# Other places for the first blocks of x, and its two read-backs issued inside the loop of layer 0

## What was changed

Blocks 0 to 3 go to places 1 to 4 in place of 0, 1, 3, 4. Block 4 still goes to place 0, which nothing has used before it, so its load has no wait; blocks 5, 6 and 7 go to places 1, 2 and 3 as before, where blocks 0, 1 and 2 lie now (block 6's place was unused until then, block 5's held block 1). The read-backs of positions 5 and 6 leave the end of layer 0's mixing, where they waited for the weights' places, and join the loop's list with the keys 4 and 12. Key 4 lies between piece 6 of xt (3) and piece 7 (5); key 12 between the store of position 0 (11) and piece 11 (13).

```diff
-FIRST_SLOT = (0, 1, 3, 4, 0, 1, 2, 3)
+FIRST_SLOT = (1, 2, 3, 4, 0, 1, 2, 3)
...
-                    if layer == 0:
-
-                        for st in range(FIRST_SLOTS, SLOTS):
-                            sp.wait_ge(prod, WS + st - FIRST_SLOTS + 1)
-                            load_x(sp, st)
...
+                    def load_again(st):
+                        load_x(sp, st)
+
...
                     todo += [(SCH * (st - SLOTS) + 21, load, st) for st in range(SLOTS, MSTEPS)]
+                    todo += [(SCH * (st - FIRST_SLOTS) + 4, load_again, st) for st in range(FIRST_SLOTS, SLOTS)]
```

## The program it belongs to

```python
# x: (8, 256, 256, 64) float32, 16 x 16 modes kept
x = x + _L0_conv_ref(_gn(x), W_res, b_res, fw0, fw1)   # silu(spectral + x @ W_res + b_res)
x = x + _L1_conv_ref(_gn(x), conv, skip_kernel, skip_bias)  # spectral + x @ skip + bias
# spectral: irfft2(modes of rfft2(x) times the weights)
# _gn: group norm over H, W and 2 channels (32 groups)
```

## Baseline

| | us |
|---|---|
| median of 3 runs | 338.95 (337.1 to 339.29) |
| the profiled execution, its own time | 337.4 |
| its span, slowest core | 335.6 (the cores: 328.4 to 335.6) |
| PE busy | 264.4 (79%) |
| DVE busy | 226.7 (68%) |
| ACT busy | 167.8 (50%) |
| POOL busy | 92.9 (28%) |

### Profiler output for the unedited kernel

One profiled execution on the slowest core, in us unless ns is written; L12 is line 12 of the kernel. 1 busy time (PEld: TensorE's weight loads), 2 busy tenths in 40 slices (PEclk: granted clock), 3 DMA queues, 4 the chain that ended last, 5 costly groups with the idle time before them and its releaser, 6 DMA issues. The chain is left out here.

```text
span 335.6 us, 8143 instructions; the slowest of 8 cores (328.4 to 335.6 us)
## 1 busy us (share of the span) xinstructions
PE 264.4 (79%) x3274; PEld 168.7 (50%) x3274; DVE 226.7 (68%) x746; ACT 167.8 (50%) x294; POOL 92.9 (28%) x100
## 2 busy tenths in 40 slices
PE   0476869683787869999897999997589589999870
PEld 0111422153353458988685886873356436555430
DVE  0068919993820476148688999978878799999210
ACT  1021422155030395678685564557525837888660
POOL 0000000000400011877685877987320300000000
PEclk9998898799698965999999999999979769999995
DMA  7996999999999996659789578746834346789996
GB/s 192 308 326 244 302 295 344 341 346 338 306 351 323 325 333 266 186 153 291 251 258 308 188 253 283 212 134 203 319 121 168 151 98 259 278 275 347 342 338 273
DMA packets 16441, 89.17 MB, mean 266 GB/s; under 512 B 1908, under 2 KB 2516, under 8 KB 10708
## 3 DMA queue, kind: packets, MB, share of 16 engines
q1 hardware_dynamic: 16404, 88.65, 79.9%
HBM read 68.20 MB, written 18.87 MB: 259 GB/s over the span
## 5 line engine op out<-in xcount | busy, mean ns | idle before, releaser
L1239 POOL TENSOR_TENSOR tiles<-tiles,act_out 128x512 f32<-128x512 f32 x63 | 79.0, 1271 | 28.0 <-ACT act_out L1196 27.5
L1118 PE MATMUL Rp<-Wskip,xts 128*128 128x128 f32 x512 | 71.3, 284 | 5.2 <-DMA xts<-in_xt 3.2
L1118 PEld LDWEIGHTS Rp<-Wskip,xts 128*128 128x128 f32 x512 | 68.6, 198 | 9.5 <-ACT act_out L1196 4.8
L227 DVE BATCH_NORM_STATS2 rows<-tiles 128x6 f32<-128x256 f32 x128 | 42.2, 411 | 27.4 <-DMA tiles<-in_x 27.3
L227 DVE BATCH_NORM_STATS2 bst<-tiles 128x6 f32<-128x64 f32 (+1 forms) x352 | 57.4, 242 | 3.3 <-POOL tiles L1239 3.2
L180 PE MATMUL Yp<-tiles,tab 128*64 128x512 f32 x128 | 36.6, 725 | 24.8 <-DMA Rt<-in_tab_r 13.0
L1196 ACT ACTIVATE act_out<-Rp,itau 128x512 f32<-128x512 f32 x64 | 43.7, 684 | 20.2 <-PE Rp L1133 18.2
L1506 ACT ACTIVATE tiles<-Rp,itau 128x512 f32<-128x512 f32 x54 | 32.7, 687 | 10.3 <-PE Rp L1440 9.1
L180 PEld LDWEIGHTS Yp<-tiles,tab 128*64 128x64 f32 x128 | 10.2, 166 | 49.4 <-issue 19.3
L536 ACT ACTIVATE xts<-Yp 128x512 f32<-128x512 f32 x16 | 9.6, 597 | 50.5 <-PE Yp L180 50.5
L667 DVE STREAM_TRANSPOSE tiles<-tiles 128x512 f32<-128x512 f32 x56 | 34.6, 674 | 0.0
(11 more groups left out here) (198 smaller groups left out, 313.7 us busy)
## 6 DMA issues: line engine op xcount, KB each, us to landing
tiles<-in_x SPq DMA_DIRECT2D x11, 2048.0 KB, 18.8
xts<-in_xt SPq DMA_DIRECT2D x32, 512.0 KB, 5.6
out<-tiles SPq DMA_DIRECT2D x14, 1024.0 KB, 7.8
tiles<-in_fw SPq DMA_DIRECT2D x4, 2048.0 KB, 18.6
more_weights_ahead<-in_fw SPq DMA_DIRECT2D x3, 2048.0 KB, 33.6
S<-in_conv SPq DMA_DIRECT2D x5, 1024.0 KB, 7.7
xts<-in_fw SPq DMA_DIRECT2D x1, 2048.0 KB, 15.7
x_dram<-tiles SPq DMA_DIRECT2D x1, 2048.0 KB, 13.5
```

The costliest lines, as they stand in the source:

```text
L227: return nc.vector.bn_stats(bst[:, st, g, :], tiles.rearrange("p t b (w c) -> p (t b w) c", c=C)[:, :, 2 * g:2 * g + 2])
L1118: last = nc.tensor.matmul(Rp[ch % BR][:, P * i:P * i + P], xts[:, u % XT, P * wp:P * wp + P], Wskip[:, :], start=i == 0, stop=False)
L1239: nc.gpsimd.tensor_tensor(chunk(ch), chunk(ch), act_out[:, ch % AO, :], ALU.add).then_inc(x1_ready, 1)
```

## Measured

| | before | after |
|---|---|---|
| median us (4 runs each) | 338.9 | 348.16 |
| the profiled execution, its own time | 337.4 | 346.58 |
| its span, slowest core | 335.6 | 344.8 |
| mean span of the 8 cores | 332.7 | 342.0 |
| PE / DVE / ACT / POOL busy | 264.4 / 226.7 / 167.8 / 92.9 | 273.2 / 225.4 / 168.5 / 93.1 |

What follows compares the result with a forecast made beforehand. Up to about 130 us the one DMA queue was taken as the bound, in layer 0's loop TensorE. 338.95 - 2.4 (block 4's early load) + 6.1 (stall for piece 11) = 342.7 us, range 336 to 346.5.

Steps and rivals of the forecast that it cites:

- strongest way to the other side: In the loop, the queue shares its engines between transfers: piece 11 hardly later, stall 0 to 1 us, about 336 us.
- this stall: In layer 0's loop, TensorE waits 6.1 us more for piece 11, behind block 6's read-back of 2.10 MB at 343 GB/s.
- the sum: Whole kernel: 338.95 us, less 2.4 for block 4's early load, plus 6.1 of stall in the loop, gives 342.7 us.
- block 5's read-back: In layer 0's loop, issued about chunk 6, where the queue was said to have room; no cost counted.
- the early load: In the first pass, block 4 issued at once fills a gap in the queue; 2.4 us of gain.
- all that follows comes some 2.4 us earlier: From the first pass through layer 0's mixing, which ends on weights from the same queue, everything moves 2.4 us earlier.
- Both rivals: Set for the experiments: the early load upsets something later; or 4.2 MB more inside the loop cost time anywhere. No chances given.
- taking the read-backs out of the mixing gives nothing: In layer 0's mixing, they stand in the queue behind the weights and xt's first four pieces; gain of nothing.
- The likeliest case: Whole kernel: 342.7 us; slower by over 1% was given a chance of 0.51.

## Looking back

### Why the prediction was right in its direction and too small in its size

Terms used here: x is read in blocks of 2.1 MB, and xt is a second, turned copy of x that the loop of layer 0 reads in pieces of 0.5 MB. The loop walks over 64 chunks, two to a piece. The mixing is the stage of layer 0 ahead of the loop. All transfers of a core go through one queue, in the order in which they are issued.

**The main cause of the loss, and the prediction had it.** Block 6's read-back, 2.1 MB, was put into the queue right behind the store of the result's block 0 and ahead of piece 11 of xt, which TensorE needs for chunk 22. The piece landed 17.2 us after its issue in place of 9.4 (core 7), and TensorE, which bounds the loop, stood still. The experiments show it. With this one read-back left in the mixing, and all else changed, the kernel took 338.42 us against 337.52 before (ratio 1.0033); the whole change has a ratio of 1.0276. With the two read-backs moved and the places left alone one run took 346.03 against 337.52. With the read-back one entry further back in the queue, behind piece 11, the long wait moved from the chunk that reads piece 11 to the one that reads piece 12, and the kernel was as slow as with the whole change (348.71 us against 339.58, ratio 1.0276). So the prediction's strongest way to the other side, a queue that shares its engines between transfers so that piece 11 comes hardly later, did not happen. The Trainium skill says on the page "DMA: Bandwidth & Descriptors", section "Two DMAs through the same engine are not ordered", that descriptors within one queue of an engine start in order but are pipelined; by that rule a transfer is hardly overtaken but no order of landing is promised, and the moved wait agrees with it. In the trace of the whole change the store, the read-back and piece 11 did land in the order of their issue on all eight cores.

**The size of this stall.** The prediction put 6.1 us on it: 2.10 MB at 343 GB/s. Measured in the mean of the eight cores, the stretch from chunk 21 to 22 grew by 6.1 us, and on core 7, the slowest, by 6.75, so this term was right in size. Luck has a part in that: the piece was late before on cores 0 and 1 alone, where TensorE waited 1.4 and 0.3 us for it, and on the six others it landed 1.0 to 2.2 us ahead of chunk 22. From issue to landing the piece took 7.1 us longer than before, not 6.1 (16.9 us in the mean against 9.8), and the store ahead of it 14.6 us in place of 12.0. The rate was read from a full stretch of the same trace; the Trainium skill has about 358 GB/s for a core whose neighbour streams too ("HBM Reference", section "Specifications (TRN2)"). The slices of the first pass before in which the queue was busy for 90% or more showed less, 295 to 346.

**The step that failed** is the sum, 338.95 - 2.4 + 6.1 = 342.7 us. It takes this one stall for the whole cost: it puts block 5's read-back at nothing and has no term for the clock after a stall. It also counts a gain of 2.4 us for the early load of block 4, which the runs do not bear out. In the mean of the cores the kernel took 9.3 us more where the sum has 3.7.

- *The clock after the stall, no term; 2.1 us.* TensorE was granted 1.00 up to the stall; the clock fell during it and was 0.50 in the 3 us behind it (core 7). The skip products (x @ W_res) of the next two chunks took 2.05 and 1.91 us in place of 1.05, and the way from chunk 22 to 24 grew by 2.4 us, 2.1 in the mean of the cores. The trace of before had shown such a fall after the pauses between the mixing and the loop (a granted clock of 0.58 from 118 to 134 us on core 0). The Trainium skill ("TensorE: Matmul & The Clock Gate", section "What's actually happening") has it that the throttled clock is the default and activity releases it; the trace agrees: 1.2 GHz after idling, 2.4 GHz before it.
- *Block 5's read-back, put at nothing; 2.0 us in the trace.* The prediction said that it is issued where the queue has room. The queue was busy for only 0.43 to 0.62 of the time there before (core 7, 140 to 149 us), but the read-back landed 12.5 us after issue, and piece 7 of xt, issued 1.85 us behind it, after 12.0 us, where it took 4.7 before. Chunk 14, which reads that piece, came 1.8 us late on core 7 and 1.2 in the mean, and the next two chunks lost 0.8 more. Room on average was less than what a piece of xt needs at its own moment. In the time of the slowest core less of it shows: with block 5's read-back in the loop and block 6's in the mixing the kernel was 0.33% slower than before, with both in the mixing 0.1%, and these intervals overlap.
- *The early load, taken as 2.4 us of gain.* With the new places alone the kernel took 337.87 us against 337.52 (ratio 1.001, 0.9972 to 1.0048): no gain that can be seen, and at best 1 us. The gap in the transfers is closed, and the first pass ends earlier, but the step "all that follows comes some 2.4 us earlier" does not hold. First, the gap of 2.4 us was that of core 0, the slowest; over the eight cores the same two windows lost 0.3 to 2.4 us, 1.35 in the mean. Second, most of that was gone at the loop. Of two kernels traced on one chip, both with the read-backs in the loop, the one with the new places had its last block of x 1.5 us earlier, its last weights of the mixing 0.4 and its loop 0.2 (117.2 us against 117.4). What changed was the spread: the latest core started 1.8 us earlier and the earliest 1.0 later. In the kernel before, while the queues of cores 0, 3, 5 and 7 ran half empty (66 to 176 GB/s from 32 to 34 us), their neighbours 1, 2, 4 and 6 moved 340 to 426 GB/s, so a core's gap was in part its neighbour's gain; that this is why the mean hardly moved fits these numbers and was not tested. Third, with the new places alone TensorE waited 1.7 us for xt in place of 0.1 to 0.5, and the loop took 108.3 us in place of 106.0 to 106.5. The cores started their loops within 3.3 us of each other, not 5.6 to 6.5, and their stores took 13.6 us to land, not 11.6 to 12.0. That the stores are slower because more of them run at the same moment would fit these traces; it was not tested by itself. That the loop started 2.2 us earlier in the trace after than in the trace before, close to the 2.4 of the sum, is therefore not shown to be the early load's doing; which chips these two traces come from is not known.

**Was it the volume or the place?** Both rivals got part. With block 6's read-back at chunk 34 in place of 12 the kernel was 1.0% slower, not 2.8%, so the place makes most of the loss; but a wait of up to 2.9 us came up at chunk 44, behind that read-back and the first weights of layer 1. The prediction also said that taking the read-backs out of the mixing gives nothing. With the new places that fits: without them the queue was busy for 0.10 of the stretch that they had filled (34 GB/s, 118 to 134 us), and the loop started at 116.9 us with them gone and at 117.2 with them in place. With the old places it started at 117.4 us with them gone and at 119.1 and 119.7 with them in place, but on other chips or on one that is not known, so the point stays open.

The sum as measured, in the mean of the cores: -2.2 up to the loop; +10.3 in the loop, of which 6.1 are the stall, 2.1 the clock behind it and 2.0 block 5's read-back (on core 7 6.75, 2.4 and, up to chunk 14, 1.8); +1.2 behind it, where four cores had a lower clock by no doing of the change. The likeliest case was 342.7 us; the median was 348.16.

### What to carry to other kernels

Before a transfer is moved, look at which small, urgent transfer will stand behind it in the same queue, how long that one has from its issue to its use, and what already stands ahead of it; free share on average does not answer that. If the engine that will wait is TensorE, add the slow clock behind the pause to the pause itself (here 2.1 us on top of a stall of 6.1). A gap read from the slowest core is that core's gap: look at the same window on all of them before it goes into a sum, and at what the neighbours moved meanwhile.

### What the runs showed of the hardware

- The store of 2.1 MB took 10.7 to 16.6 us to land over all traces and cores; a read of that size is worth 6.1 us at the 343 GB/s of a full stretch.
- One pause of TensorE with 6.6 us of recorded wait cost another 2.4 us through the granted clock: 1.00 before it, 0.50 behind it. Over the eight cores, waits of 4.0 to 7.9 us cost 1.6 to 2.6 us so. A wait of 1.7 us at chunk 14 on core 7 left the clock at 1.00; one of 2.3 us on core 5 was followed by 0.50 (149 to 152 us).
- A piece of xt of 0.5 MB landed 4.7 us after its issue on core 7 in the half-empty queue before, 12.0 us when it was issued 1.85 us behind a read of 2.1 MB, and 17.2 us behind a store and a read of 2.1 MB each.
- In layer 1, with TensorE busy for 9.5 to 10.0 of 10 us on all eight cores, pairs of neighbouring cores were granted 0.81 together while the others of the same die had 1.00. The windows view of cores 0, 2 and 7 after, one row each (the clock is the third number from the end):

```profile
295.00:305.00 10.00, 9.97 (x272) 5.63 (x264) 9.85 (x18) 9.16 (x17) 0.00 (x0) 1.00 0.67 260
```
```profile
295.00:305.00 10.00, 10.00 (x289) 5.25 (x288) 9.18 (x16) 8.42 (x15) 0.00 (x0) 0.81 0.66 256
```
```profile
295.00:305.00 10.00, 10.00 (x304) 6.02 (x304) 9.13 (x16) 8.79 (x15) 0.00 (x0) 0.81 0.73 283
```

  The Trainium skill ("TensorE: Matmul & The Clock Gate", section "Seeing it yourself") tells of a peak-current limiter at 13/16 of the clock that takes a whole die once three of its cores run dense matmuls. The level agrees (13/16 is 0.81); that it takes the whole die does not, here it took cores 2, 3, 6 and 7 and left 0, 1, 4 and 5.
